# Quantised attention: scores copied to SBUF in the pass of the maximum, exponentials of 2048 columns, units in pairs

### Which function is being tuned?

```python
q = fq_sym(norm(x) @ Wq.T)            # integers of -127..127 times a scale per token and head
k = fq_sym(ctx @ Wk.T); v = fq_sym_by_channel(ctx @ Wv.T)
scores = q @ k.T * HEAD_DIM ** -0.5   # per head, 2048 x 2048
p = softmax(scores)
p = round(p / (max(p) / 255)) * (max(p) / 255)   # 8-bit unsigned levels per row
x = x + g * (p @ v @ Wp.T)
```

### Which lines change?

VectorE's pass over the scores becomes a `tensor_scalar` that multiplies 1024 columns by the scale, writes them to SBUF as float32 and accumulates their maximum; the second half starts from the first half's maximum. The halves of two units alternate, so that a half doesn't follow directly on the one whose maximum it needs. A PSUM slot of two banks comes free after this pass. ScalarE makes the shifts of two units in one instruction and one exponential of 2048 columns from SBUF for each unit, with one row sum. The score matmuls read the queries of 32 rows directly, without the padded copies by GpSimd. The rings of SBUF buffers get four places, the values follow eight units behind, and ScalarE copies the output of each block of queries from one of two PSUM banks.

```diff
...
-                    chained(nc.vector.tensor_scalar(scales_, scales_, float(HD) ** -0.5, None, ALU.mult))
-                    nc.vector.tensor_scalar_mul(neg_sq[:, :, :], sq[:, :, :], -1.0)
+                    nc.vector.tensor_scalar(scales_, scales_, float(HD) ** -0.5, None, ALU.mult)
...
         units = NB * NH
-        RING = 3
-        LAG = 5
-        QUARTERS, QW, BANKS = 4, 512, 7
-        bank = lambda m: m % BANKS
-
-        def runs(u):
-
-            m = QUARTERS * u
-            return [(0, 1), (1, 1), (2, 1), (3, 1)] if bank(m + 1) == BANKS - 1 else [(0, 1), (1, 2), (3, 1)]
-
-        exponentiated = [0]
-        for u in range(units):
-            start = exponentiated[-1]
-            for k, (q, n) in enumerate(runs(u)):
-                exponentiated += [start + k + 1] * n
-        qb = sb("qb", [P, 2, GH, NG // 2, P], F16)
-        mx = sb("mx", [P, 2, 4])
-        mm = sb("mm", [P, 2])
-        nb = sb("nb", [P, 2])
-        sums = sb("sums", [P, NB * NH, QUARTERS])
+        RING = 4
+        LAG = 8
+        SLOTS, HALVES, HW, QW = 3, 2, 1024, 512
+        mx = sb("mx", [P, RING, HALVES])
+        nb = sb("nb", [P, 2, 2])
+        sums = sb("sums", [P, NB * NH])
+        scores = sb("scores", [P, RING, T])
         U8, U16 = mybir.dt.uint8, mybir.dt.uint16
         e8 = sb("e8", [P, RING, T], U8)
         eT = sb("eT", [P, RING, NB // 2, P], U16)
         pT = sb("pT", [P, RING, NB, P], BF16)
-        s_qz, s_q, s_S, s_E, s_mx, s_mm2, s_nb, s_cast, s_V, s_o = map(sem, (
-            "qz", "q", "S", "E", "mx", "mm2", "nb", "cast", "V", "o"))
+        s_S, s_mx, s_nb, s_E, s_cast, s_V, s_o = map(sem, ("S", "mx", "nb", "E", "cast", "V", "o"))
         s_X = [sem(f"X{i}") for i in range(RING)]
+
+        def part(n):
+
+            pair, i = divmod(n, 4)
+            return 2 * pair + i % 2, i // 2
+
         with ExitStack() as pctx:
 
-            S = pctx.enter_context(nc.psum_tensor("qa_S", [P, BANKS, QW], F32))
-            O = pctx.enter_context(nc.psum_tensor("qa_O", [P, NH * HD], F32))
+            S = pctx.enter_context(nc.psum_tensor("qa_S", [P, SLOTS, HW], F32))
+            O = pctx.enter_context(nc.psum_tensor("qa_O", [P, 2, 512], F32))
 
             with nc.Block() as block:
                 @block.sync
                 def _(sp):
                     for u in range(units):
-                        sp.wait_ge(s_E, exponentiated[QUARTERS * (u + 1)])
+                        sp.wait_ge(s_E, u + 1)
                         if u >= RING:
                             sp.wait_ge(s_cast, u - RING + 1)
                         sp.dma_start_transpose(eT[:, u % RING, :, :], e8[:, u % RING, :].bitcast(U16)).then_inc(s_X[u % RING], 16)
 
                 @block.gpsimd
                 def _(pool):
-                    nc.gpsimd.memset(sums[:, :, QUARTERS - 1:QUARTERS], 0.0).then_inc(s_qz, 1)
-                    nc.gpsimd.memset(qb[:, :, :, :, :], 0.0).then_inc(s_qz, 1)
-                    pool.wait_ge(s_qz, 2)
-
-                    def queries(t, half, j):
-                        rows = slice(j * SLOT, (j + 1) * SLOT)
-                        nc.gpsimd.tensor_copy(qb[rows, half, j, :, :],
-                                              qT[rows, half * 2:half * 2 + 2, t * P:(t + 1) * P]).then_inc(s_q, 1)
-                        pool.wait_ge(s_q, (t * 2 + half) * GH + j + 1)
-
-                    def cast(u):
+                    for u in range(units):
                         pool.wait_ge(s_X[u % RING], 16 * (u // RING + 1))
                         if u >= RING:
                             pool.wait_ge(s_V, u - RING + 1)
                         pairs = eT[:, u % RING, :, :].rearrange("p b q -> p (b q)").bitcast(U8).rearrange("p (b q r) -> p b r q", q=P, r=2)
                         nc.gpsimd.tensor_copy(pT[:, u % RING, :, :].rearrange("p (b r) q -> p b r q", r=2), pairs).then_inc(s_cast, 1)
 
-                    for half in range(2):
-                        for j in range(GH):
-                            queries(0, half, j)
-                    for u in range(units):
-                        t, h = divmod(u, NH)
-                        cast(u)
-                        if t + 1 < NB and h % 8 >= 4:
-                            if h % 8 == 4:
-                                pool.wait_ge(s_S, QUARTERS * (t * NH + h // 8 * 8 + 8))
-                            pool.wait_ge(s_cast, u + 1)
-                            queries(t + 1, h // 8, h % 4)
-
                 @block.tensor
                 def _(pe):
-                    def scores(m):
-                        u, q = divmod(m, QUARTERS)
+                    def fill(n):
+                        u, half = part(n)
                         t, h = divmod(u, NH)
-                        g, j = h // GH, h % GH
-                        if h % 8 == 0 and q == 0:
-                            pe.wait_ge(s_q, t * 2 * GH + (h // 8 + 1) * GH)
-                        if m >= BANKS:
-                            pe.wait_ge(s_E, exponentiated[m - BANKS + 1])
-                        nc.tensor.matmul(S[:, bank(m), :], qb[:, g // 2, j, g % 2, :], kT[:, g, q * QW:(q + 1) * QW],
-                                         start=True, stop=True).then_inc(s_S, 1)
+                        g, j = divmod(h, GH)
+                        rows = slice(j * SLOT, (j + 1) * SLOT)
+                        if n >= SLOTS:
+                            pe.wait_ge(s_mx, n - SLOTS + 1)
+                        for q in range(HW // QW):
+                            first = half * HW + q * QW
+                            last = nc.tensor.matmul(S[:, n % SLOTS, q * QW:(q + 1) * QW], qT[rows, g, t * P:(t + 1) * P],
+                                                    kT[rows, g, first:first + QW], start=True, stop=True)
+                        last.then_inc(s_S, 1)
 
                     def values(u):
                         t, h = divmod(u, NH)
                         pe.wait_ge(s_cast, u + 1)
-                        if h == 0 and t >= 1:
-                            pe.wait_ge(s_o, t)
+                        if h == 0 and t >= 2:
+                            pe.wait_ge(s_o, t - 1)
                         for b in range(NB):
-                            last = nc.tensor.matmul(O[:, h * HD:(h + 1) * HD], pT[:, u % RING, b, :],
+                            last = nc.tensor.matmul(O[:, t % 2, h * HD:(h + 1) * HD], pT[:, u % RING, b, :],
                                                     V[:, b, h * HD:(h + 1) * HD], start=b == 0, stop=b == NB - 1)
                         last.then_inc(s_V, 1)
 
-                    for m in range(3):
-                        scores(m)
-                    for u in range(units + LAG):
-                        if u < units:
-                            scores(QUARTERS * u + 3)
-                        if u >= LAG:
-                            values(u - LAG)
-                        if u + 1 < units:
-                            for q in range(3):
-                                scores(QUARTERS * (u + 1) + q)
+                    for p in range((units + LAG) // 2):
+                        for i in range(2):
+                            if 2 * p < units:
+                                fill(4 * p + 2 * i)
+                                fill(4 * p + 2 * i + 1)
+                            if 2 * p + i >= LAG:
+                                values(2 * p + i - LAG)
 
                 @block.scalar
                 def _(act):
-                    act.wait_ge(s_qz, 1)
-                    for u in range(units):
-                        t, h = divmod(u, NH)
-                        act.wait_ge(s_nb, u + 1)
-                        if u >= RING:
-                            act.wait_ge(s_X[u % RING], 16 * (u // RING))
-                        for k, (q, n) in enumerate(runs(u)):
-                            b = bank(QUARTERS * u + q)
-                            nc.scalar.activation(e8[:, u % RING, q * QW:(q + n) * QW], S[:, b:b + n, :].rearrange("p b c -> p (b c)"), ACT.Exp,
-                                                 bias=nb[:, u % 2:u % 2 + 1], scale=sq[:, t, h:h + 1],
-                                                 accum_out=sums[:, u, k:k + 1]).then_inc(s_E, 1)
+                    def output(t):
+                        act.wait_ge(s_V, t * NH + NH)
+                        nc.scalar.activation(sh.H[:, t, :], O[:, t % 2, 0:NH * HD], ACT.Copy).then_inc(s_o, 1)
+
+                    for p in range(units // 2):
+                        act.wait_ge(s_mx, 4 * p + 4)
+                        nc.scalar.activation(nb[:, p % 2, :], mx[:, 2 * p % RING:2 * p % RING + 2, 1], ACT.Copy, bias=LN255, scale=-1.0).then_inc(s_nb, 1)
+                        act.wait_ge(s_nb, p + 1)
+                        for i in range(2):
+                            u = 2 * p + i
+                            if u >= RING:
+                                act.wait_ge(s_X[u % RING], 16 * (u // RING))
```

(45 more changed lines are left out.)

### What does the profiler show before the change?

The page is one execution under the profiler, slowest core; times in us unless marked ns, Lnnn a source line. Parts: engine busy times, 40 slices in busy tenths (PEclk is TensorE's granted clock), DMA queues, the critical chain, the costliest instruction groups (busy, mean ns, idle before and its releaser), DMA issues. The chain is left out here.

```text
span 2491.3 us, 50587 instructions
## 1 busy us (share of the span) xinstructions
PE 2056.4 (83%) x17593; PEld 1137.9 (46%) x17617; DVE 1787.2 (72%) x3578; ACT 1513.2 (61%) x2762; POOL 922.9 (37%) x860
## 2 busy tenths in 40 slices
PE   4867999999987868999967688888888888577856
PEld 2344656565654644788634233333333333344533
DVE  5776755555555578433568899999999999666975
ACT  3454633333346755433325799999999999444555
POOL 5730000000003626000433577777777777305301
PEclk9778999999988979999977555555555555687989
DMA  6351112222123044122220254555554544101011
GB/s 201 86 229 61 67 64 67 67 67 64 67 88 98 3 169 167 39 69 65 77 94 1 56 93 91 93 91 92 92 93 91 91 92 91 29 23 47 15 16 35
DMA packets 384881, 195.42 MB, mean 78 GB/s; under 512 B 312301, under 2 KB 355311, under 8 KB 382703
## 3 DMA queue, kind: packets, MB, share of 16 engines
q1 hardware_dynamic: 381617, 184.47, 29.9%
q0 software_dynamic: 3072, 8.39, 1.0%
HBM read 94.99 MB, written 23.09 MB: 47 GB/s over the span
## 5 line engine op out<-in xcount | busy, mean ns | idle before, releaser
L2509 ACT ACTIVATE qa_e<-qa_S,qa_nb,qa_sq 128x512 uint8<-128x512 f32 (+1 forms) x805 | 708.8, 891 | 15.3 <-DVE qa_nb L2524 8.7
L2520 DVE TENSOR_REDUCE qa_mx<-qa_S 128x1 f32<-128x512 f32 x1024 | 636.3, 681 | 10.2 <-PE qa_S L2475 7.9
L2475 PE MATMUL qa_S<-qa_kT,qa_qb 128*128 128x512 f16 x1024 | 533.3, 608 | 116.4 <-ACT qa_e L2509 103.9
L2451 POOL CAST qa_pT<-qa_eT 128x2048 bf16<-128x2048 uint8 x256 | 483.4, 1891 | 209.5 <-DMA qa_eT<-qa_e 147.2
L2475 PEld LDWEIGHTS qa_S<-qa_kT,qa_qb 128*128 128x128 f16 x1024 | 89.8, 106 | 456.1 <-ACT qa_e L2509 440.1
L1116 POOL MEMSET rms_nothing<- 128x512 f16 x1 | 0.5, 524 | 580.9 <-POOLq L3516 580.9
L973 PE MATMUL moe_G<-hT,moe_W 128*128 (+1 forms) x792 | 193.7, 381 | 7.1 <-DVE moe_zero L941 7.1
L913 ACT ACTIVATE moe_ap<-moe_a 128x512 f16<-128x512 f32 x132 | 83.1, 629 | 191.6 <-DVE moe_a L935 191.6
L982 PE MATMUL moe_O<-moe_W,moe_ap 128*128 (+1 forms) x1584 | 194.5, 273 | 4.1 <-DVE moe_ap L937 4.1
L2484 PEld LDWEIGHTS qa_O<-qa_V,qa_pT 128*128 128x128 bf16 x4096 | 161.9, 107 | 74.3 <-issue 65.9
L973 PE MATMUL moe_U<-hT,moe_W 128*128 (+1 forms) x792 | 193.7, 381 | 0.0
(11 more groups left out here) (441 smaller groups left out, 3436.7 us busy)
## 6 DMA issues: line engine op xcount, KB each, us to landing
moe_wb<-weights_T SPq DMA_DIRECT2D x264, 128.0 KB, 2.8
moe_W<-in_moe_w SPq DMA_DIRECT2D x40, 384.0 KB, 11.8
moe_W<-in_moe_w SPq DMA_DIRECT2D x11, 1152.0 KB, 16.9
moe_xs_rows<-rms_nothing SPq DMA_DIRECT2D x46, 128.0 KB, 1.9
moe_ys_rows<-moe_ys SPq DMA_DIRECT2D x23, 256.0 KB, 2.1
conv_rows<-conv_parts SPq DMA_DIRECT2D x16, 256.0 KB, 3.2
qa_eT<-qa_e SPq DMA_TRANSPOSE x256, 3.0
conv_qst<-conv_rows SPq DMA_DIRECT2D x96, 32.0 KB
```

What stands on the lines that cost most here:

```text
L2451: nc.gpsimd.tensor_copy(pT[:, u % RING, :, :].rearrange("p (b r) q -> p b r q", r=2), pairs).then_inc(s_cast, 1)
L2475: nc.tensor.matmul(S[:, bank(m), :], qb[:, g // 2, j, g % 2, :], kT[:, g, q * QW:(q + 1) * QW], start=True, stop=True).then_inc(s_S, 1)
L2509: nc.scalar.activation(e8[:, u % RING, q * QW:(q + n) * QW], S[:, b:b + n, :].rearrange("p b c -> p (b c)"), ACT.Exp, bias=nb[:, u % 2:u % ...
L2520: nc.vector.reduce_max(mx[:, i, q:q + 1], S[:, bank(m + q), :], axis=AXX).then_inc(s_mx, 1)
```

### How long did it take before?

| What | Value |
|---|---|
| Time, median of 3 runs | 2492.87 us (2491.57 to 2494.02) |
| Span of the profiled execution | 2491.3 us |
| Busy in the whole span: PE, DVE, ACT, POOL | 2056.4, 1787.2, 1513.2, 922.9 us |
| First and last start of the score matmuls | 1386.7 and 2128.3 us |
| Busy in 1574 to 1760 us (186 us): PE, DVE, ACT, POOL | 160.05, 180.88, 181.96, 133.78 us |
| Granted TensorE clock there | 0.51 |

### Faster or slower?

Change in run time: -4.6%.

The changed kernel takes 2377.11 us (2374.65 to 2383.3) against 2493.44 in the same comparison: a ratio of 0.9539, 95% interval 0.9524 to 0.9554. The profiled spans are 2491.3 us before and 2375.4 after, 115.9 us apart. From the first score matmul to the end of the last exponential it was 746.5 us before (1386.7 to 2133.2) and is 638.0 after (1384.4 to 2022.4): 108.5 us of the difference lie in the attention loop, 2.3 ahead of it and 5.1 behind it.

A forecast was written before the change was run, and what follows sets the result against it. TensorE was taken as the highest limit, 2.5 to 2.6 us a unit; about 2.55 with friction against 2.91 saves 0.36 us 256 times, 92 us, less about 1 us for the reduction: 2400 us, in 2340 to 2470.

The forecast's parts named there:

- both as nearly full: Attention loop before the change: VectorE and ScalarE both nearly full in a unit of 2.91 us.
- The copying pass: VectorE's two passes of 1024 columns: no more than the four maxima's 2.48 us, estimated 2.3 to 2.5 a unit.
- The feared slow pass: VectorE's copying pass at 1.5 us or more, 3.05 us a unit, kernel about 2530 us; slower given 0.09.
- its 2.55 and its 92 us: Attention loop: about 2.55 us a unit after the change, saving 0.36 us 256 times, 92 us.
- The friction that was allowed for the three PSUM slots: Attention loop: some friction of a shallow ring of three PSUM slots, within the 2.55 us a unit; no separate size.
- TensorE's term: Attention loop matmuls: four scores 1.70 us, sixteen values 0.62, gaps 0.2 to 0.3; 2.5 to 2.6 a unit.
- a gap of 0.2 to 0.3: TensorE in the attention loop: gaps before the value matmuls, 0.2 to 0.3 us a unit.
- The clock: TensorE in the attention loop: the lower granted clock, 0.5, was expected to stay.
- ScalarE's term of the forecast: Attention loop: exponential of 2048 columns about 2.04 us; with half a shift, its wait and the output's copy, 2.3.
- Outside the loop: The sum's short reduction was to add about 1 us.

### Why the prediction held, and which of its terms did not

The forecast was 2400 us in 2340 to 2470, and 2377 was measured. The direction was right, and so was the view that VectorE and ScalarE both had to get shorter. The sum was made with the wrong engine's term: TensorE's, forecast at 2.5 to 2.6 us a unit, where VectorE's 2.47 set the time. That the two lie so close is luck, and the 2377 near the forecast owes something to it.

**The main cause.** VectorE set the time of a unit before and after. Before, it started a unit's four maxima 2.84 us after the last unit's: 2.48 us of maxima and 0.36 for two small instructions chained by waits, and with some waits for ScalarE, the output copies and the ends of the loop a unit came to 2.91. After, two passes follow each other without a gap, 2.47 us. The loop went from 746.5 to 638.0 us. The small instructions and their waits, 0.36 us 256 times, are 92 us of these 108.5 (worked out from the starts: no run took them alone away from the kernel before); the 14 us that lighter exponentials alone gave back in the kernel before are nearly all of the rest. The output of each block, which ScalarE copies after the change, took VectorE 6.6 us in all; added to the others it makes a little more than what was measured. With the shift alone put back on VectorE the kernel took 2409.57 us, 32.5 more, as the 0.24 us by which each pair got longer say.

**It took both engines.** With two of VectorE's four maxima left out, the kernel before fell only to 2463.89 us, where ScalarE was full at 2.77 us a unit. With half of each exponential left out it fell only to 2480.4, where VectorE's chain stood at 2.83. The change lowers both: ScalarE to at most 2.15 (2.00 for an exponential, half a shift, a part of an output). The forecast had seen both as nearly full and counted both.

**The copying pass.** The forecast gave a unit's two passes no more than the time of its four maxima, with a possible saving of two fixed costs: 2.3 to 2.5 us. The upper part was right: 1.21 and 1.26 us for 1024 columns, against 1.24 for two maxima of 512, as four took 2.48. No fixed cost was saved. The Trainium skill says in "VectorE: DVE Perf Modes", Why PSUM operands drop a tier, that a source in PSUM holds float32 to one element per cycle. The trace agrees: a unit's second pass took 1342 ns for 1024 columns in a run with the shift put back on VectorE and 807 ns for 512 in a run that left out half of that pass, 1.04 ns a column, where plain `tensor_scalar` passes of float32 from SBUF to SBUF in the kernel before took 427 ns for 512 columns and 686 for 1024, 0.51 a column. Those passes have no accumulator either, so no run shows which of the two, the PSUM source or the accumulator, makes the difference. The feared slow pass of 1.5 us did not come.

**The step that failed: TensorE.** The forecast took it for the highest limit, 2.5 to 2.6 us a unit, and built its 2.55 and its 92 us on that. With half of VectorE's second pass left out, the kernel took 2287.43 us, and TensorE kept up at 2.11 us a unit. The friction that was allowed for the three PSUM slots did not show either: after the change VectorE waited 3.4 us in the whole loop. Two errors are in TensorE's term. The gap ahead of the values is nearly hidden: after the change a unit's sixteen value matmuls take 0.53 us from their first weights to the next scores, where 0.62 and a gap of 0.2 to 0.3 were counted. And the score matmuls were added up as if they followed each other at 0.425 us, though with queries of 32 rows those of two heads can overlap: in about half of the groups of four in that run the third began 0.05 us after the second. No run took the overlap away by itself, so how much of the error is its share stays open.

**The clock** stayed at 0.50 in the loop, as forecast. It didn't set the time, since TensorE waited for VectorE: 228.9 us of idle time ahead of its score weights end with a pass of VectorE.

**Merging the exponentials** was not needed: in two halves of 1024 columns the kernel took 2379.65 us, since ScalarE then stands at 2.39 us a unit, under VectorE's 2.47. ScalarE's term of the forecast, 2.3 for the merged form, was a little high: it ran at 2.11 where it was full.

**Outside the loop** 1 us was forecast and 7.4 came: 2.3 ahead of it, where TensorE no longer waits for GpSimd's first query copies, and 5.1 behind. Of the latter 1.22 us is the reduction of the row sums, which is gone. The feed-forward's matmuls behind the loop also got shorter, a mean of 426 ns where it was 449 for 512 columns, with a higher granted clock (0.88 in 2060 to 2120 us against 0.81 in 2170 to 2236 before). Why the clock rose earlier there was not tried.

### What carries over to other kernels?

When two engines stand within a few per cent of each other, cut each one's work in a run of its own before you value a change: here the limits 2.83 and 2.77 showed at once that only a change to both could give 0.4 us a unit. Small instructions chained by waits on the limiting engine are worth their whole distance from start to start, as long as no other engine's limit stands in the way, and here a pass that already read everything took over the maximum and a copy at no extra time. A term for an engine that waits a lot should be taken from a run in which it doesn't wait; here busy time and the distances between starts, taken where TensorE waited, overstated its need.

### What did the runs show of the hardware?

The reading of VectorE's accumulator (84 to 100 ns) starts together with the next pass, and a first half is followed by the next start after 1.20 or 1.21 us, less than the 1.29 us that it lasts; a start value from SBUF adds about 0.06 us (1297 against 1358 ns).

Score matmuls with queries in different groups of 32 rows overlap. With VectorE's second pass shortened, four of them started within 0.9 us in about half of the groups, the second and the third no more than 0.06 us apart, where matmuls in one stream start about 0.4 us apart; the values behind them began 1.41 us after the first. In the others the third had to wait for its slot. One such group from its second matmul on, and the weights of the third:

```profile
1703.54 1.08 PE L2443 MATMUL qa_S<-qa_kT,qa_qT 32*128 32x512 f16 x3
...
1703.58 0.13 PEld L2443 LDWEIGHTS qa_S<-qa_kT,qa_qT 32*128 32x128 f16 x2 [0.33 <-DVE qa_scores L2497]
```

The Trainium skill says the same in "TensorE: Matmul & The Clock Gate", Part 3: Packing small matmuls: matmuls on different row groups of the array run at the same time. The starts agree that these overlap; the ends are modelled in the profile and say nothing on it.
